# A graph network with an on-chip eigensolver: three bisection passes with two twisted runs, and a block reflector made in hops between the products of the first layer

**Profile.** One profiled execution on the slowest core, in us unless ns is written; L12 is line 12 of the kernel. 1 busy time (PEld: TensorE's weight loads), 2 busy tenths in 40 slices (PEclk: granted clock), 3 DMA queues, 4 the chain that ended last, 5 costly groups with the idle time before them and its releaser, 6 DMA issues.

```text
span 1287.4 us, 19190 instructions
## 1 busy us (share of the span) xinstructions
PE 1027.8 (80%) x4529; PEld 758.4 (59%) x4529; DVE 929.3 (72%) x4341; ACT 662.7 (51%) x2099; POOL 237.5 (18%) x793
## 2 busy tenths in 40 slices
PE   5888777777779566830397998698999999999996
PEld 3666666666665223620265997477864444667885
DVE  6888787777779999999688554567645435555776
ACT  3555555555549796500253543012779555555655
POOL 5444444444440100000000000000000000000296
PEclk9999999999999898855598999799999999999998
DMA  5000000000000000000000000000000000000013
GB/s 158 1 2 1 2 2 1 1 2 1 2 1 1 1 1 0 1 1 31 35 1 0 1 0 1 1 0 1 1 1 0 1 0 1 1 1 1 1 42 90
DMA packets 11663, 12.37 MB, mean 10 GB/s; under 512 B 688, under 2 KB 9136, under 8 KB 11312
## 3 DMA queue, kind: packets, MB, share of 16 engines
q1 hardware_dynamic: 11568, 11.37, 3.0%
HBM read 7.17 MB, written 4.19 MB: 9 GB/s over the span
## 4 chain that ended last, share of the span: by engine, by line
PE 49%; DVE 32%; ACT 13%; issue 5%; DVEq 1%; POOL 0%; ACTq 0%; POOLq 0%
PE bank L1842 12%; PE bank L1850 8%; PE bank L1509 7%; DVE whh_sb L545 6%; DVE sg L781 3%; ACT colw L1240 3%; ACT sm L1243 3%; DVE sg L784 2%; PE bank L1742 2%; DVE RT L545 2%; PE bank L1708 2%; PE bank L1753 2%; ACT VR L1234 2%; ACT OT L1452 2%; PE bank L1719 2%
## 5 line engine op out<-in xcount | busy, mean ns | idle before, releaser
L1509 PE MATMUL bank<-RT 128*128 128x128 f32 (+62 forms) x504 | 173.0, 441 | 83.9 <-DVE RT L545 72.1
L1509 PEld LDWEIGHTS bank<-RT 128*128 128x128 f32 x504 | 126.4, 312 | 133.1 <-DVE RT L545 131.0
L1842 PE MATMUL bank<-H,wih_sb 128*128 128x256 f32 (+2 forms) x624 | 203.0, 474 | 2.1 <-ACT OT L1452 2.1
L1452 ACT ACTIVATE OT<-bank,bsum 128x256 f32<-128x256 f32 (+2 forms) x312 | 150.5, 565 | 92.9 <-PE bank L1850 77.6
L1842 PEld LDWEIGHTS bank<-H,wih_sb 128*128 128x128 f32 x624 | 117.4, 190 | 79.2 <-issue 48.9
L483 POOL TENSOR_TENSOR lnt<-stx 128x16 f32<-128x16 f32 x3 | 1.0, 336 | 681.9 <-DVE stx L1156 681.9
L1850 PE MATMUL bank<-OT,whh_sb 128*128 128x256 f32 (+2 forms) x384 | 113.8, 439 | 3.7 <-DVE OT L1145 3.7
L545 DVE SCALAR_TENSOR_TENSOR whh_sb<-sg,noff,wih_sb 128x15 f32<-128x15 f32 x504 | 95.1, 230 | 0.4
L1850 PEld LDWEIGHTS bank<-OT,whh_sb 128*128 128x128 f32 x384 | 72.0, 190 | 39.1 <-issue 13.6
L1509 PE MATMUL bank<-RT,buf 128*128 128x127 f32 (+62 forms) x252 | 84.5, 433 | 0.9 <-DVE buf L545 0.4
L1245 ACT ACTIVATE colw<-buf,mt 128x1 f32<-128x1 f32 x126 | 37.2, 295 | 81.3 <-POOL mt L424 81.3
(11 more groups left out here) (476 smaller groups left out, 2453.0 us busy)
## 6 DMA issues: line engine op xcount, KB each, us to landing
out<-X SPq DMA_DIRECT2D x16, 256.0 KB, 2.6
wih_sb<-wih SPq DMA_DIRECT2D x1, 1024.0 KB, 4.8
whh_sb<-whh SPq DMA_DIRECT2D x1, 1024.0 KB, 7.0
mat<-mats SPq DMA_DIRECT2D x1, 704.0 KB, 5.6
adj_sb<-adj SPq DMA_DIRECT2D x1, 64.0 KB, 1.9
adjT_sb<-adj_t SPq DMA_DIRECT2D x1, 64.0 KB, 1.9
X<-x SPq DMA_DIRECT2D x4, 0.5 KB, 10.4
col<-cols SPq DMA_DIRECT2D x1, 23.0 KB, 2.1
```

What stands on the lines that cost most here:

```text
L1452: ins = a.activation(cut(to, w), cut(gate_bank(w, h, j), w), GATE_FN[j], bias=bsum[:, 4 * (w - 1) + j:4 * (w - 1) + j + 1])
L1509: return t.matmul(dst, column.to_broadcast([N, N]), sel, start=True, stop=True)
L1842: ins = t.matmul(cut(gate_bank(w, h, j), w), wih_sb[:, w - 1, j * D:(j + 1) * D], x_in, start=(w < SKIPS or i == 0 or j in (0, 2)), stop=( ...
```

**Old kernel.**

| quantity | value |
|---|---|
| median of 3 runs | 1289.38 us (1288.45 to 1290.81) |
| the profiled execution's own time | 1289.2 us |
| its span | 1287.4 us |
| PE busy | 1027.8 us (80%) |
| DVE busy | 929.3 us (72%) |
| ACT busy | 662.7 us (51%) |
| POOL busy | 237.5 us (18%) |
| chain that ended last, by engine | PE 49%, DVE 32%, ACT 13%, issue 5% |

**Task.**

```python
def _L1_gnn_ref(features, A, W1, b1, W2, b2):
    deg = jnp.sum(A, axis=0) + jnp.sum(A, axis=1) - jnp.diagonal(A)
    d_inv_sqrt = jnp.where(deg > 0, jax.lax.rsqrt(deg), 0.0)
    L = jnp.diag(deg) - A
    L_norm = d_inv_sqrt[:, None] * L * d_inv_sqrt[None, :]
    _, U = jnp.linalg.eigh(L_norm)
    agg = jnp.einsum('mn,bnd->bmd', U.T, features)
    h = jax.nn.relu(agg @ W1 + b1)
    out = h @ W2 + b2
    return jnp.einsum('nm,bmd->bnd', U, out)
...
x = _layernorm(x + _L0_gnn_ref(x, adj, ...), axis=-1)   # aggregate, 2 linear layers with batch norm
x = _layernorm(x + _L1_gnn_ref(x, adj, ...), axis=-1)   # the one above
x = _layernorm(x + _L2_gnn_ref(x, ..., adj, src, dst), axis=-1)
x = _layernorm(x + _L3_gnn_ref(x, adj, ...), axis=-1)   # two graph layers, then four LSTMs
```

**Change tried.** Four bisection passes become three. The twisted run is done twice: after the first, each eigenvalue gets the Rayleigh correction `LAM += GAMR / N2`, clamped to its last interval (`LO`, and `HI` which is now kept). The building of the block reflector moves from behind the first layer into it: its start into the third and fifth steps of phase `a0`, its 16 hops into the two waits for batch-norm factors (`WY_GAP0`, `WY_GAP1`) and between groups of `c0` and `d0` (`WY_C`, `WY_D`). GpSimd's seven products `BTn` move ahead of the first batch-norm factors, and phase `d0` uses banks 5 and 6 instead of 4 and 5.

```diff
-PASSES = 4
+PASSES = 3
-ROUNDS = 1
+ROUNDS = 2
+WY_GAP0 = range(0, 4)
+WY_C = {0: 4, 3: 5, 6: 6, 9: 7, 12: 8}
+WY_GAP1 = range(9, 12)
+WY_D = {0: 12, 3: 13, 6: 14, 9: 15}
...
 # GpSimd: from behind the second batch_scale to ahead of the first
+            pool.wait_ge(wy["copied"], 1)
+            for j in range(LEVELS):
+                gp.tensor_tensor(BTn[j], NTn, level_mask[j], ALU.mult).then_inc(wy["scaled"], 1)
...
 # VectorE
+            did(axpy(sc(HI), sc(STEP), PROBES + 1.0, sc(LO)))
             link(axpy(sc(LAM), sc(STEP), (PROBES + 1) / 2.0, sc(LO)))
...
-                link(v.reciprocal(sc(CNT), sc(N2)))
                 if rnd < ROUNDS - 1:
+                    link(v.reciprocal(sc(CNT), sc(N2)))
                     link(axpy(sc(LAM), sc(GAMR), sc(CNT), sc(LAM)))
+                    link(v.tensor_scalar(sc(LAM), sc(LAM), sc(LO), sc(HI), ALU.max, ALU.min))
...
 # ScalarE (wy_start, wy_keep hold the copies that stood behind phase d0)
+                if s == 4:
+                    wy_start()
             act.wait_ge(a0["squared"], NC0 * G)
...
+            for h in WY_GAP0:
+                wy_keep(h)
             act.wait_ge(a0["scaled"], 1)
...
+                if s - 2 in WY_C:
+                    wy_keep(WY_C[s - 2])
...
+            for h in WY_GAP1:
+                wy_keep(h)
             act.wait_ge(c0["scaled"], 1)
...
+                if s - 2 in WY_D:
+                    wy_keep(WY_D[s - 2])
...
 # TensorE
+            def wy_hop(h):
+                j = h // 2
+                x_now, y_now = XY[j % 2][:, 0:N], XY[j % 2][:, N:2 * N]
+                pe.wait_ge(wy["copied"], h + 2)
+                if h == 2 * LEVELS:
+                    t.matmul(bank[3][:, 0:N], y_now, VT, start=True, stop=True).then_inc(wy["product"], 1)
+                elif h == 2 * LEVELS + 1:
+                    t.matmul(bank[4][:, 0:N], VTnT, G1, start=True, stop=False)
+                    t.matmul(bank[4][:, 0:N], ident, ident, start=False, stop=True).then_inc(wy["product"], 1)
+                elif h % 2 == 0:
+                    pe.wait_ge(wy["scaled"], j + 2)
+                    t.matmul(bank[3][:, 0:N], BTn[j], x_now, start=True, stop=True).then_inc(wy["product"], 1)
+                else:
+                    t.matmul(bank[4][:, 0:N], y_now, P1n, start=True, stop=False)
+                    t.matmul(bank[4][:, 0:N], ident, x_now, start=False, stop=True)
+                    t.matmul(bank[4][:, N:2 * N], P1n, y_now, start=True, stop=False)
+                    t.matmul(bank[4][:, N:2 * N], ident, y_now, start=False, stop=True).then_inc(wy["product"], 1)
...
+                if s == 2:
+                    pe.wait_ge(wy["scaled"], 1)
+                    t.matmul(bank[3][:, 0:N], VTn, V, start=True, stop=True)
+                    turn(bank[3][:, N:2 * N], V)
+                    turn(bank[3][:, 2 * N:3 * N], VTn).then_inc(wy["product"], 1)
                 if s == COUNTED:
                     ask()
                     t.matmul(bank[0][:, 0:1], scr[:, :], ones[:, 0:1], start=True, stop=True).then_inc(s_pe, 1)
+            pe.wait_ge(a0["squared"], NC0 * G)
+            for h in WY_GAP0:
+                wy_hop(h)
...
+                if g in WY_C:
+                    wy_hop(WY_C[g])
+            for h in WY_GAP1:
+                wy_hop(h)
...
+                if g in WY_D:
+                    wy_hop(WY_D[g])
```

More of the change, by code:

```diff
@@ L461, in _ @@
             batch_scale(4, 1, c("g2"), c("be2")).then_inc(c0["scaled"], 1)
-            pool.wait_ge(wy["copied"], 1)
-            for j in range(LEVELS):
-                gp.tensor_tensor(BTn[j], NTn, level_mask[j], ALU.mult).then_inc(wy["scaled"], 1)
             done_steps = [0]
@@ L1248, in _, with wy_start, wy_keep @@
                              ).then_inc(s_scaled, 1)
+            def wy_start():
+                act.wait_ge(wy["product"], 1)
+                a.activation(NTn, bank[3][:, 0:N], ACT.Copy).then_inc(wy["copied"], 1)
+                a.activation(buf[2][1][:, 0:2 * N], bank[3][:, N:3 * N], ACT.Copy)
+                a.activation(XY[0][:, 0:N], ident, ACT.Copy)
+                a.activation(XY[0][:, N:2 * N], ident, ACT.Copy).then_inc(wy["copied"], 1)
+            def wy_keep(h):
+                j = h // 2
+                act.wait_ge(wy["product"], h + 2)
+                if h == 2 * LEVELS:
+                    a.activation(G1, bank[3][:, 0:N], ACT.Copy).then_inc(wy["copied"], 1)
+                elif h == 2 * LEVELS + 1:
+                    a.activation(QT[:, :], bank[4][:, 0:N], ACT.Copy).then_inc(wy["copied"], 1)
+                elif h % 2 == 0:
+                    a.activation(P1n, bank[3][:, 0:N], ACT.Copy).then_inc(wy["copied"], 1)
+                else:
+                    a.activation(XY[(j + 1) % 2], bank[4][:, 0:2 * N], ACT.Copy).then_inc(wy["copied"], 1)
             def hid(g, j):
@@ L1313, in _ @@
                     act.wait_ge(d0["tr"], g + 1)
[L1314 to L1329, removed]
+                    a.activation(X[:, g * GW:(g + 1) * GW], bank[5 + g % 2][:, :], ACT.Copy).then_inc(d0["added"], 1)
+                if s - 2 in WY_D:
+                    wy_keep(WY_D[s - 2])
             act.wait_ge(s_sq, 2)
@@ L1605, in _ @@
                     pe.wait_ge(d0["added"], g - 1)
-                t.matmul(bank[4 + g % 2][:, :], ident, X[:, g * GW:(g + 1) * GW], start=True, stop=False)
+                t.matmul(bank[5 + g % 2][:, :], ident, X[:, g * GW:(g + 1) * GW], start=True, stop=False)
                 for i in range(TPG):
-                    ins = t.matmul(bank[4 + g % 2][:, i * N:(i + 1) * N], buf[0][g % 2][:, i * N:(i + 1) * N], ident,
+                    ins = t.matmul(bank[5 + g % 2][:, i * N:(i + 1) * N], buf[0][g % 2][:, i * N:(i + 1) * N], ident,
                                    start=False, stop=(i == TPG - 1))
                 ins.then_inc(d0["tr"], 1)
[L1612 to L1631, removed]
+                if g in WY_D:
+                    wy_hop(WY_D[g])
             ask()
```

**After the run.** Faster: a run takes 1.1% less time than it did.

The changed kernel takes 1274.28 us (median of 4 runs, 1274.11 to 1275.91) against 1289.26 us before (4 runs, 1288.45 to 1290.81): 15.0 us less. The ratio is 0.9885, with a 95% interval from 0.9868 to 0.9902. The span of the profiled execution falls from 1287.4 to 1272.7 us.

What follows compares the result with a forecast made beforehand. VectorE's chain of small linked operations was taken to bound the kernel from the bisection to the second layer's first products; -45.4 us for a pass and +30.4 us for a run gave -15.0 us, so 1274.4 us, range 1271 to 1277.5.

Steps and rivals of the forecast that it cites:

- The pass: VectorE's bisection: one pass removed, priced at the shorter 45.39 us rather than the last one's 46.77 us, so -45.4 us.
- The wait for TensorE's count in the first pass: First bisection pass on VectorE: the wait for the first pass's count should stay hidden; no size given.
- The run: VectorE after the bisection: one twisted run added, 30.2 us plus links, +30.4 us net of the reciprocal the last round drops.
- three links: VectorE's added twisted run: correction, clamp and upper bound, some three more links at about 0.2 us.
- The hops: Block reflector moved into the first layer: worth nothing by itself, as ScalarE idles 46.93 us for VectorE after 560.7.
- The clock: TensorE before the second layer: idles at granted clock 0.50 in both kernels, first products pay for it as before.
- The way to a slower kernel: Second layer on TensorE: low clock lasting a further 20 us costs about 20 us, giving 1294; slower had chance 0.02.

**Why the prediction was right.**

The main cause of the measured outcome: from the first bisection pass to the end of the last twisted run VectorE works through one chain of linked operations, almost without a gap, and the change takes 45.5 us of bisection out of that chain (187.43 us of passes become 141.90) and puts 30.5 us of a second twisted run into it (30.19 us of runs become 60.72). The sum, -15.0 us, is what was measured: 1289.26 to 1274.28 us. The forecast was 1274.4 us. The mechanism was right; that the forecast lies within 0.2 us of the median is partly luck, as terms off by 0.1 to 0.5 us cancel and the four executions of the changed kernel lie between 1274.11 and 1275.91 us.

**The pass.** Forecast -45.4 us, measured -45.53. The last pass of the kernel before was 1.4 us longer than the one ahead of it, and the forecast took off the shorter one, on the ground that GpSimd's seven products, which lay in that last pass, would go on costing VectorE time, only in the first. The trace shows this: the first pass grew by 0.92 us, at the place where the products now stand. The forecast did not see that 0.41 us of the last pass before was a gap in which the profile shows no wait, and which is gone (the first line is GpSimd's products in the last pass before, the second, from the chain of waits, the gap):

```profile
534.05 2.93 POOL L464 TENSOR_TENSOR wide<-buf,wide 128x128 f32<-128x128 f32 x7 [32.81 <-ACT buf L1317]
...
570.42 0.41 issue
```

Against this, the last pass of the changed kernel is 0.30 us longer than the one ahead of it, mostly because it also sets `LAM` and `HI`. The two nearly cancel. The wait for TensorE's count in the first pass, which the forecast took to be hidden, is not: VectorE stood still 0.48 us for it in both kernels, so it drops out.

**The run.** Forecast +30.4 us, measured +30.53: the first run, with three links more than the last one, takes 30.70 us, the last one 30.02. The forecast's own terms, a run of 30.2 us and three links less one at about 0.2 us each, add up to 30.6 and not to 30.4, a slip of 0.2 us. With the second run left out of the changed kernel, the statistics behind the runs start 30.54 us earlier.

**The hops.** Forecast nothing, because before the change the reflector was complete at 560.7 us and ScalarE then waited 46.93 us for VectorE's run to end. With the reflector put back behind the first layer and all else as in the changed kernel, the time was 1274.48 us, and ScalarE still waited 37.99 us. With the hops alone, on four passes and one run, it was 1290.44 us against 1290.65, a ratio of 1.0001 (0.9989 to 1.0013). One pass fewer shows how far this holds: with two passes the runs end before a reflector at the old place does, and VectorE waits 4.31 us for it (1233.96 us against 1230.17 with the hops, one execution of each).

**The clock.** Forecast that the second layer starts at half clock as before and pays the same. From the statistics behind the last run to the end the kernel took 679.90 us before and 680.36 us after. The way to a slower kernel, a low clock that lasts on into the second layer, did not come about: in both kernels the layer's first two groups of products were at half clock (2.06 and 2.08 us for eight products) and the third at full clock (1.16 us). A kernel with the second run left out had its third group at half clock too (2.08 us), and of the 30.5 us that VectorE saved it gave back 4.2 us, in one execution.

**What to carry to other kernels.**

Where one engine runs a chain of small linked operations without a gap, price a change by whole passes: read the starts of one line in the chain of waits and subtract. Work on other engines beside such a chain is worth moving only as far as its end lies behind the chain's end; the idle time of the engine that waits for the chain tells how far it is from counting, and shortening the chain by more than that makes it count. Look at the granted clock behind the place of the change too, not only at the place: in the kernel with the second run left out, part of the time saved was lost again in stretches where TensorE's clock was at half and had been at full.

**What the runs showed that was not expected.**

**The reflector's products at two clocks.** The same chain of products and copies, one level of which is two products and two copies, went at 2.49 us a level where TensorE stood at full clock and 3.71 us at half clock. The stretches of the kernel before, and then of the changed kernel with the reflector put back behind the first layer:

```profile
542.00:556.00 14.00, 10.64 (x38) 8.29 (x37) 14.00 (x99) 2.64 (x8) 0.00 (x0) 0.50 0.00 1
```

```profile
536.00:550.00 14.00, 9.43 (x60) 7.33 (x59) 12.66 (x71) 3.58 (x11) 2.05 (x5) 1.00 0.01 1
```

In both TensorE had come out of the same phase of the first layer; in the kernel before the levels became slow from the third on, some 7 us into the chain, in the other all seven went at 2.49 us (from 543.98 to 547.69 us in the one, from 541.26 to 543.75 us in the other). No run here tells why. The Trainium skill, "TensorE: Matmul & The Clock Gate", section "What's actually happening", says that the throttled state is the default and that activity releases it; the traces agree where TensorE idles (0.00 us busy in the 30 us of the last run, clock 0.50); that does not tell these two chains apart.

**The clock rises one group later in the shorter kernels.** In the kernel before, the changed kernel and the two that undo one part of the change (the reflector put back, the hops alone), the second layer's third group of eight products took 1.16 us. In the three kernels with a shorter VectorE chain (the second run left out, and two passes with either place of the reflector) it took 2.08 us. From the statistics to the end these three took 684.6, 681.5 and, without the 4.31 us wait, 681.3 us, the four others 679.7 to 680.4 us. There is one trace of each, and why the clock rose later is open.

**GpSimd slows the short accumulates.** While GpSimd did its seven 128x128 products (401.80 to 404.74 in the changed kernel), pairs of VectorE's 128x15 accumulates took longer, and the reciprocals between them did not. The timeline of VectorE in the changed kernel, with GpSimd's line ahead of it:

```profile
401.80 2.94 POOL L436 TENSOR_TENSOR wide<-buf,wide 128x128 f32<-128x128 f32 x7 [19.53 <-ACT buf L1258]
```

```profile
401.37 0.37 DVE L548 SCALAR_TENSOR_TENSOR whh_sb<-sg,noff,wih_sb 128x15 f32<-128x15 f32 x2
401.66 0.24 DVE L784 RECIPROCAL sg<-whh_sb 128x15 f32<-128x15 f32 x1
...
401.95 0.75 DVE L548 SCALAR_TENSOR_TENSOR whh_sb<-sg,noff,wih_sb 128x15 f32<-128x15 f32 x2
402.62 0.24 DVE L784 RECIPROCAL sg<-whh_sb 128x15 f32<-128x15 f32 x1
...
402.90 0.62 DVE L548 SCALAR_TENSOR_TENSOR whh_sb<-sg,noff,wih_sb 128x15 f32<-128x15 f32 x2
...
403.73 0.62 DVE L548 SCALAR_TENSOR_TENSOR whh_sb<-sg,noff,wih_sb 128x15 f32<-128x15 f32 x2
```

Three pairs take 0.75, 0.62 and 0.62 us instead of 0.37, together 0.9 us, which is the growth of the first pass (0.92 us). In the changed kernel with the reflector put back behind the first layer the products fell into the first twisted run, which was 1.5 us longer than in the changed kernel: there 128x64 operations with two inputs took 0.49 us instead of 0.26. So what the overlap costs depends on the operations that it meets. The Trainium skill, "SBUF — State Buffer", section "SBUF: two separate sides", has VectorE operations with two inputs in SBUF and GpSimd operations that read SBUF exclude each other on a shared port; the trace agrees in kind, with the two-input accumulates stretched and the one-input reciprocals at 0.24 us throughout.
